# Later q k transposes, earlier W1 loads, an earlier zero row and a merged last W1 slice

### Which function is being tuned?

```python
def layer(x, wqkv, qs, ksc, wo, lg, lb, w1, b1, w2, b2):
    h = shift_token(x)                    # columns 512..1023 come from the row before, row 0 gets zeros
    q, k, v = split(h @ wqkv)             # 8 heads of 64
    q, k = l2norm(q) * qs, l2norm(k) * ksc
    q, k = rotary_xpos(q, k)
    x = x + local_attention(q, k, v) @ wo # window 512, looks back one window
    h = layernorm(shift_token(x)) * lg + lb
    a, g = split(h @ w1 + b1)             # 2730 columns each
    return x + (a * gelu(g)) @ w2 + b2

xn = layernorm(x)
s = gated_unit(xn)      # layer norm, silu(n @ W_hidden), silu(n @ W_qk), softmax of q^T k, W_out
f = layer(layer(xn, ...0), ...1)
out = x + s * silu(f)
```

### What was edited?

It does four things. The transposes of QR run one tile later in both projections, QR has two buffers, and the first rotary product is written into QR itself, to which T2 is then added. W1 slices 3 to 5 are issued before the first group's W2 rows, in the first layer at the start of its loads, in the second between the last additions of b2. The zero row of the second layer's token shift is written before the last W2 group's additions of layer 0 instead of after them. The last W1 slice has only 42 real columns (REST) of `a` and of `g`: its `g` columns are put at columns 64 to 105 of the `a` half, one product of 8 matmuls gives both, ACT reads partitions 64 to 105 of it, and PROD, bias and W2 are cut to 42 partitions.

```diff
--- before.py
+++ after.py
@@ -19,6 +19,7 @@
 WIN = 512
 HID, HIDP = 2730, 2816
 KH = HIDP // 128
+REST = HID - 128 * (KH - 1)
 GROUPS = (((0, 8), (8, 15), (15, 22)), ((0, 7), (7, 14), (14, 22)))
 EPS = 1e-5
 STAT_STEPS = (31, 47, 63)
@@ -90,7 +91,10 @@
     w1ag = np.zeros((2, KH, D, 256), f32)
     for m in range(KH):
         w1ag[:, m, :, 0:128] = w1a[:, :, m * 128:(m + 1) * 128]
-        w1ag[:, m, :, 128:256] = w1g[:, :, m * 128:(m + 1) * 128]
+        if m < KH - 1:
+            w1ag[:, m, :, 128:256] = w1g[:, :, m * 128:(m + 1) * 128]
+        else:
+            w1ag[:, m, :, 64:64 + REST] = w1g[:, :, m * 128:m * 128 + REST]
     g["w1ag"] = w1ag
     w2p = np.zeros((2, HIDP, D), f32)
     w2p[:, :HID, :] = w2
@@ -102,6 +106,7 @@
     b1g[:, :HID] = b1[:, HID:]
     tcol = lambda a, n: np.ascontiguousarray(
         a.reshape(2, n, 128).transpose(2, 0, 1).reshape(128, 2 * n))
+    b1g[:, HIDP - 64:HIDP - 64 + REST] = b1g[:, HIDP - 128:HIDP - 128 + REST]
     g["b1a_t"] = tcol(b1a, KH)
     g["b1g_t"] = tcol(b1g, KH)
     g["flg_t"] = tcol(asf(inputs["L0_ffn_ln_g"]), 8)
@@ -281,9 +286,9 @@
         self.SQ = [at("SQ0", [128, D], F32, 182), at("SQ1", [128, D], F32, 94)]
         self.QSUM = at("QSUM", [128, QKD], F32, 188)
         self.QN = [at("QN0", [128, D], BF16, 198), at("QN1", [128, D], BF16, 98)]
-        self.T1 = [at("T1a", [128, D], BF16, 200), at("T1b", [128, D], BF16, 100)]
         self.T2 = [at("T2a", [128, D], BF16, 202), at("T2b", [128, D], BF16, 102)]
-        self.QR = [at("QR0", [128, D], BF16, 204), at("QR1", [128, D], BF16, 104)]
+        self.QR = [[at("QR00", [128, D], BF16, 200), at("QR01", [128, D], BF16, 204)],
+                   [at("QR10", [128, D], BF16, 100), at("QR11", [128, D], BF16, 104)]]
 
         self.PTG = [at("PTG0", [128, 2 * 5120], BF16, 160), at("PTG1", [128, 2 * 5120], BF16, 160)]
         self.PB = [at("PB0", [128, 2, 1280], BF16, 201), at("PB1", [128, 2, 1280], BF16, 98)]
@@ -525,8 +530,8 @@
                 self.pe_qk_half(pe, 0, t - lag)
             if t < NT:
                 self.pe_qkv(pe, 0, t)
-            if 1 <= t <= NT:
-                self.pe_qk_t(pe, 0, t - 1)
+            if 2 <= t <= NT + 1:
+                self.pe_qk_t(pe, 0, t - 2)
 
     def pe_shift_t(self, pe, l, t):
         sem, T = self.sem, 16 * l + t
@@ -564,7 +569,7 @@
             pe.wait_ge(sem["qkt_ev"], T)
         for b in range(8):
             mm = pe.transpose(self.bank_bf(5)[:, b * 128:(b + 1) * 128],
-                              self.QR[l][:, b * 128:(b + 1) * 128], self.ident[:])
+                              self.QR[l][t % 2][:, b * 128:(b + 1) * 128], self.ident[:])
         mm.then_inc(sem["qkt_tp"], 1)
 
     def qk_bank(self, hf, t):
@@ -782,7 +787,10 @@
         ch = sem["dve_chain"]
         dve.wait_ge(sem["qn_done"], T + 1)
         qn = self.QN[l][:].rearrange("p (a h d) -> p a h d", a=2, d=DH)
-        t1 = self.T1[l][:].rearrange("p (a h d) -> p a h d", a=2, d=DH)
+        qr = self.QR[l][t % 2]
+        t1 = qr[:].rearrange("p (a h d) -> p a h d", a=2, d=DH)
+        if t >= 2:
+            dve.wait_ge(sem["qkt_tp"], T - 1)
         t2 = self.T2[l][:].rearrange("p (a h d) -> p a h d", a=2, d=DH)
         tab = self.TAB[:, t, :, :].rearrange("p (a f) d -> p a f d", f=2)
         for a in range(2):
@@ -796,9 +804,7 @@
                                   op=ALU.mult).then_inc(ch, 1)
         self.dc += 6
         dve.wait_ge(ch, self.dc)
-        if T >= 1:
-            dve.wait_ge(sem["qkt_tp"], T)
-        dve.tensor_tensor(self.QR[l][:], self.T1[l][:], self.T2[l][:], op=ALU.add
+        dve.tensor_tensor(qr[:], qr[:], self.T2[l][:], op=ALU.add
                           ).then_inc(sem["qr_done"], 1)
         dve.wait_ge(sem["qr_done"], T + 1)
 
@@ -808,7 +814,7 @@
         dve.memset(self.VB[:], 1.0).then_inc(sem["vb_set"], 1)
         dve.wait_ge(sem["vb_set"], 1)
         self.dve_ln_a(dve, 0)
-        for t in range(-3, NT + 1):
+        for t in range(-3, NT + 2):
             if 0 <= t < NT:
                 self.dve_qk_sq(dve, 0, t)
             if t + 4 < NT:
@@ -819,8 +825,8 @@
                 self.dve_ln_c(dve, t + 2)
             if t + 3 < NT:
                 self.dve_ln_b(dve, t + 3)
-            if t >= 1:
-                self.dve_qk_ev(dve, 0, t - 1)
+            if t >= 2:
+                self.dve_qk_ev(dve, 0, t - 2)
             if 0 <= t < NT:
                 self.dve_qk_rot(dve, 0, t)
 
@@ -1558,9 +1564,12 @@
                 pool.wait_ge(sem[f"rsh{s}"], self.rsh_val[15 - (15 - s) % 3])
         pool.wait_ge(sem["lt_tp"], 16 * (l + 1))
         pool.wait_ge(sem["wo_mm"], 32 * (l + 1))
+        if l == 0:
+            for m in range(3, 6):
+                self.pool_w1(pool, 0, m)
         for gi, (m0, m1) in enumerate(GROUPS[l]):
             self.pool_w2(pool, l, gi)
-            for m in range(m0, m1):
+            for m in range(max(m0, 3), m1):
                 if m + 3 < KH:
                     self.pool_w1(pool, l, m + 3)
             if l == 0 and gi == 1:
@@ -1580,6 +1589,14 @@
         I = 88 * l + i
         p, old = self.pair[l][i], self.before[l][i]
         pe.wait_ge(sem[f"w1_in{m % 3}"], self.w1_val(l, m))
+        if m == KH - 1:
+            pe.wait_ge(sem["prod"], 88 * l + old + 1)
+            for k in range(DT):
+                mm = pe.matmul(self.bank(2 * p + 1), self.W1[m % 3][:, k, 0:128],
+                               self.NTF[:, k, c * 512:(c + 1) * 512],
+                               start=(k == 0), stop=(k == DT - 1))
+            mm.then_inc(sem["a_mm"], 1)
+            return
         for side, done, free, b in ((1, sem["gg_mm"], sem["gelu"], 2 * p),
                                     (0, sem["a_mm"], sem["prod"], 2 * p + 1)):
             if old >= 0:
@@ -1604,8 +1621,10 @@
                     pe.wait_ge(sem["x_add"], q - 1)
                 for m in range(m0, m1):
                     i = m - m0
-                    mm = pe.matmul(self.bank(6 + c), self.PROD[:, i, t * 128:(t + 1) * 128],
-                                   self.W2[i // 4][:, i % 4, c * 512:(c + 1) * 512],
+                    rows = REST if m == KH - 1 else 128
+                    mm = pe.matmul(self.bank(6 + c),
+                                   self.PROD[0:rows, i, t * 128:(t + 1) * 128],
+                                   self.W2[i // 4][0:rows, i % 4, c * 512:(c + 1) * 512],
                                    start=(i == 0), stop=(m == m1 - 1))
                 mm.then_inc(sem["x_mm"], 1)
 
@@ -1627,7 +1646,14 @@
         m, c = self.units[i]
         if i >= 3:
             act.wait_ge(sem["prod"], I - 2)
-        act.wait_ge(sem["gg_mm"], I + 1)
+        if m == KH - 1:
+            act.wait_ge(sem["a_mm"], I + 1)
+            act.activation(self.GE[0:REST, i % 3, :],
+                           self.PS[64:64 + REST, 2 * self.pair[l][i] + 1, :], AF.Gelu,
+                           bias=self.b1g[64:64 + REST, KH * l + m:KH * l + m + 1]
+                           ).then_inc(sem["gelu"], 1)
+            return
+        act.wait_ge(sem["gg_mm"], 84 * l + i + 1)
         act.activation(self.GE[:, i % 3, :], self.bank(2 * self.pair[l][i]), AF.Gelu,
                        bias=self.b1g[:, KH * l + m:KH * l + m + 1]).then_inc(sem["gelu"], 1)
 
@@ -1643,10 +1669,11 @@
         m0 = max(g[0] for g in GROUPS[l] if g[0] <= m)
         dve.wait_ge(sem["a_mm"], I + 1)
         dve.wait_ge(sem["gelu"], I + 1)
-        dve.scalar_tensor_tensor(self.PROD[:, m - m0, c * 512:(c + 1) * 512],
-                                 self.bank(2 * self.pair[l][i] + 1),
-                                 self.b1a[:, KH * l + m:KH * l + m + 1],
-                                 self.GE[:, i % 3, :], op0=ALU.add, op1=ALU.mult
+        rows = REST if m == KH - 1 else 128
+        dve.scalar_tensor_tensor(self.PROD[0:rows, m - m0, c * 512:(c + 1) * 512],
+                                 self.PS[0:rows, 2 * self.pair[l][i] + 1, :],
+                                 self.b1a[0:rows, KH * l + m:KH * l + m + 1],
+                                 self.GE[0:rows, i % 3, :], op0=ALU.add, op1=ALU.mult
                                  ).then_inc(sem["prod"], 1)
 
     def dve_ffn(self, dve, l):
@@ -1661,6 +1688,8 @@
                         dve.wait_ge(sem[f"vgst{p}"], 16 * 8)
                 self.dve_prod(dve, l, i)
                 i += 1
+            if l == 0 and gi == 2:
+                dve.memset(self.XNH[1][0:1, 16 % 3, :], 0.0).then_inc(sem["xnh_zero"], 1)
             for t in range(NT):
                 for c in range(2):
                     q = 96 * l + 32 * gi + 2 * t + c
@@ -1686,13 +1715,13 @@
         sem = self.sem
         pe.wait_ge(sem["wqkv_in"], 16 * DT)
         pe.wait_ge(sem["prod"], 88)
-        for t in range(NT + 2):
+        for t in range(NT + 3):
             if t < NT:
                 self.pe_shift_t(pe, 1, t)
             if 1 <= t <= NT:
                 self.pe_qkv1_tile(pe, t - 1)
-            if t >= 2:
```

(16 more changed lines are left out.)

### Where does the old version spend its time?

One profiled execution on the slowest core, in us unless ns is written; L12 is line 12 of the kernel. 1 busy time (PEld: TensorE's weight loads), 2 busy tenths in 40 slices (PEclk: granted clock), 3 DMA queues, 4 the chain that ended last, 5 costly groups with the idle time before them and its releaser, 6 DMA issues.

```text
span 2508.6 us, 36428 instructions; the slowest of 8 cores (2483.7 to 2508.6 us)
## 1 busy us (share of the span) xinstructions
PE 2234.7 (89%) x11832; PEld 1030.3 (41%) x11832; DVE 1217.1 (49%) x2104; ACT 953.5 (38%) x1772; POOL 758.4 (30%) x600
## 2 busy tenths in 40 slices
PE   4787888999999899899999997989899678999998
PEld 1333334444443344344444443434444333444443
DVE  5776115778765640022324234765777651423228
ACT  3666353565643674311010112534666431010122
POOL 4111332676573374401002005036623340000100
PEclk9989999999999899999999998989999689999999
DMA  9211511000016534354531403048332424231329
GB/s 176 72 59 35 101 30 34 1 1 1 1 34 165 135 79 85 64 71 56 83 36 19 62 1 57 20 113 208 76 91 83 99 74 64 33 45 21 59 37 332
DMA packets 194771, 176.59 MB, mean 70 GB/s; under 512 B 80188, under 2 KB 153244, under 8 KB 194332
## 3 DMA queue, kind: packets, MB, share of 16 engines
q0 software_dynamic: 84368, 70.40, 19.3%
q1 hardware_dynamic: 110220, 103.85, 14.2%
HBM read 193.05 MB, written 29.36 MB: 89 GB/s over the span
## 4 chain that ended last, share of the span: by engine, by line
PE 65%; DVE 14%; issue 7%; DMA 5%; ACT 5%; POOL 2%; DVEq 0%; SPq 0%; ACTq 0%; POOLq 0%
PE PS L1588 23%; PE PS L1607 11%; PE PS L1431 7%; PE PS L1034 4%; PE PS L1002 4%; PE PS L596 3%; PE PS L953 2%; PE PS L989 2%; DMA W1s<-w1ag 2%; PE PS L1709 2%; PE PS L958 1%; ACT PB L1096 1%; DVE RMX L1250 1%; DVE TR L1247 1%; PE PS L1394 1%
## 5 line engine op out<-in xcount | busy, mean ns | idle before, releaser
L1588 PE MATMUL PS<-NTF,W1s 128*128 128x512 bf16 x2816 | 620.1, 383 | 27.2 <-DMA W1s<-w1ag 22.1
L1646 DVE SCALAR_TENSOR_TENSOR PROD<-PS,b1a,GE 128x512 bf16<-128x512 f32 x176 | 131.9, 751 | 620.6 <-PE PS L1588 479.3
L1588 PEld LDWEIGHTS PS<-NTF,W1s 128*128 128x128 bf16 x2816 | 276.9, 99 | 366.1 <-issue 42.9
L1631 ACT ACTIVATE GE<-PS,b1g 128x512 bf16<-128x512 f32 x176 | 120.7, 688 | 690.1 <-PE PS L1588 690.1
L1145 DVE TENSOR_REDUCE NM<-PS 128x1 f32<-128x640 f32 (+4 forms) x256 | 178.9, 735 | 157.5 <-PE PS L958 155.8
L1087 ACT ACTIVATE PTG<-PS 128x640 bf16<-128x640 bf16 (+4 forms) x256 | 164.1, 641 | 222.2 <-PE PS L989 221.8
L1002 PE MATMUL PS<-QK 128*128 128x512 bf16 x1024 | 246.2, 386 | 0.9 <-ACT QK L655 0.9
L1431 PE MATMUL PS<-A,WH 128*128 128x512 bf16 x1024 | 229.2, 384 | 5.4 <-DVE TR L1212 2.7
L1096 ACT ACTIVATE PB<-PS,NM 128x640 bf16<-128x640 f32 (+4 forms) x256 | 183.7, 727 | 49.4 <-DVE NM L1145 48.5
L1673 DVE TENSOR_TENSOR R<-R,PS 128x512 f32<-128x512 f32 x192 | 131.4, 687 | 143.4 <-PE PS L1607 143.4
L1607 PE MATMUL PS<-W2a,PROD 128*128 128x512 bf16 x768 | 197.0, 379 | 2.9 <-DVE R L1673 2.6
(11 more groups left out here) (167 smaller groups left out, 3041.4 us busy)
## 6 DMA issues: line engine op xcount, KB each, us to landing
W1s<-w1ag POOLq DMA_DIRECT2D x44, 512.0 KB, 5.9
VGT<-vg_scr SPq DMA_DIRECT2D x32, 512.0 KB, 5.1
XT<-x SPq DMA_DIRECT2D x16, 512.0 KB, 3.8
WH<-whag POOLq DMA_DIRECT2D x16, 512.0 KB, 8.1
R<-x SPq DMA_DIRECT2D x16, 512.0 KB, 5.8
vg_scr<-VG POOLq DMA_DIRECT2D x16, 512.0 KB, 3.6
XR<-x SPq DMA_DIRECT2D x32, 256.0 KB, 6.2
s_scr<-SO SPq DMA_DIRECT2D x32, 256.0 KB, 4.4
```

The costliest lines, as they stand in the source:

```text
L1588: mm = pe.matmul(self.bank(b), self.W1[m % 3][:, k, side * 128:(side + 1) * 128], self.NTF[:, k, c * 512:(c + 1) * 512], start=(k == 0), s ...
L1631: act.activation(self.GE[:, i % 3, :], self.bank(2 * self.pair[l][i]), AF.Gelu, bias=self.b1g[:, KH * l + m:KH * l + m + 1]).then_inc(sem[ ...
L1646: dve.scalar_tensor_tensor(self.PROD[:, m - m0, c * 512:(c + 1) * 512], self.bank(2 * self.pair[l][i] + 1), self.b1a[:, KH * l + m:KH * l ...
```

### How long did it take before?

| what | us |
|---|---|
| time, median of 3 runs | 2508.93 |
| lowest and highest run | 2506.99 and 2509.67 |
| the profiled execution's own time | 2510.12 |
| its span on the slowest core | 2508.6 |
| spans of the 8 cores | 2483.7 to 2508.6 |
| busy on the slowest core: PE / PEld / DVE / ACT / POOL | 2234.7 / 1030.3 / 1217.1 / 953.5 / 758.4 |
| mean granted TensorE clock of the 8 cores | 0.950 to 0.958 |

### What did the forecast say?

The prediction took PE to bound the kernel nearly everywhere, so PE's removed waits and work come off the end. Its terms, 32 + 9 + 9 + 11 + 14 = 75 us, gave about 2434; it predicted 2435 us, range 2418 to 2455.

### What happened to the run time?

Run time went down by 2.4%.

| what | before, us | after, us |
|---|---|---|
| time, median of 4 runs | 2508.59 | 2449.10 |
| lowest and highest run | 2506.99, 2509.67 | 2445.84, 2452.86 |
| the profiled execution's own time | 2510.12 | 2452.86 |
| its span on the slowest core | 2508.6 | 2451.3 |
| mean granted clock, lowest and highest core | 0.950, 0.958 | 0.960, 0.966 |

The ratio of after to before is 0.9764, 95% interval 0.9747 to 0.9781: 59 us less. The mean span of the eight cores fell from 2497.5 to 2442.6 us.

The account below looks back on a forecast made before the run.

Parts of the forecast that it names:

- PE's wait for QR held back the next tile's transposes: First projection: 3.2 us of PE a tile wait for QR, delaying DVE's norms; one tile later DVE sets 13.5, not 15.7.
- The term of 32 us for the first projection: First projection: later QR transposes save 2.2 us a tile for some 15 tiles, 32 us; the size trusted least.
- The second projection, 9 us: Second projection: ten tiles take 69.28 us with PE busy 61.93; 0.7 us a tile can go, 9 with the stage's ends.
- The early zero row, 9 us: Second layer's token shift: first shifted rows load during the last W2 group; of 14.3 us of XNH waits, 9 go.
- W1 slice 3 of layer 1 ahead of the W2 rows, 11 us: Second layer: slice 3's load, queued behind seven W2 rows, caused a 13.2 us wait; issued first, nearly hidden: 11 us.
- The merged last slice: Last W1 slice, both layers: 64 matmuls dropped at 0.22 us each, 14 us, with no wait behind them.
- The strongest way to a slower kernel: Feed-forward parts: denser work lowers the clock to 0.89, adding about 114 us, giving 2548; slower by over 0.2%: chance 0.01.
- 925 us of dense stretches: Feed-forward parts: some 925 us of dense stretches, the time a clock fall to 0.89 would lengthen by about 114 us.

### Why the prediction held, and which two of its terms were too large

The forecast was 2435 us, 2418 to 2455; measured were 2449.1 us. The main cause of the gain is the later transposes of QR (the rotated q and k of a tile): 35 us of the 59. The first projection ended 24.4 us sooner, and the second took 10.4 us less from its first to its last QR addition. With the late transposes and the two QR buffers alone, the first projection ended 24.9 us sooner than in the kernel before, and the mean span of the eight cores fell by 35.1 us; with the other three parts alone it fell by 22.9.

- That PE's wait for QR held back the next tile's transposes and so DVE's norms, and that DVE would then set the pace at 13.5 us a tile: shown. It came out as 13.7, 12.2 of DVE work and 1.5 of gaps. When only TensorE's order was changed, so that the next tile's transposes went ahead of the wait, with one buffer and the wait still there (2.0 us a tile), the pace was 13.8 and the stage ended 20.8 us sooner. DVE's wait for the norms had been 13.2 us in six tiles and was 1.3.
- The term of 32 us for the first projection, 2.2 us for some 15 tiles (which is 33), was too large: it measured 24.4. The pace was read from tiles in the middle and does not hold for all. Between the fourth and the thirteenth QR addition the distance fell from 141.3 to 123.4 us, 2.0 us a tile for nine tiles. The first three intervals gave only 3.0 us together: they were at 12 to 15 us already, with the `W_qk` product just beginning. The last three gave 4.1: they were at 10 to 12 us before, as the layer norm work of later tiles has run out there. The first QR came 1.3 us later.
- The second projection, 9 us: it gave 10.4 (106.0 to 95.6 us from its first to its last QR addition), with PE now the limit at 98% busy.
- The early zero row, 9 us: the distance from the last W2 group to the first QR gave 8.1. The first shifted rows are there when the last W2 group ends, and PE starts at once in place of after 8.4 us; the third tile's rows still make it wait 4.2 us, as their cast needs the first transposes.
- W1 slice 3 of layer 1 ahead of the W2 rows, 11 us: it gave 11.1. The load was on the chain for 19.3 us and is for 8.2; PE's wait there fell from 13.2 to 2.0 us. In layer 0 the waits for slices 1 and 2 stayed, 9.0 us before and 9.1 after.
- The merged last slice, "14 us, with no wait behind them": this step failed; it gave 4.0. The 64 matmuls did go, 6.9 us in each layer. But the W2 matmuls, cut to 42 rows, were taken to cost what full ones do. Each costs 0.21 us more, and 32 of them lengthened the last W2 group of layer 0 from 48.36 to 54.93 us: a net gain of 0.3 us. In layer 1 DVE's additions and final products had held PE up, so part of the price is hidden (PE's waits for the additions fell from 2.6 to 0.5 us), and 3.7 us stayed. With all 128 rows put back in these products, and nothing else, the group of layer 0 took 48.35 us again, the end of layer 1 was 2.8 us shorter, and the mean span of the cores was 10.4 us below that of the changed kernel: with the 4.0, the forecast 14. The price could have been read before: in the kernel before, each eight full `W_qk` products with one bias product of 1 row take 2.15 us, where nine full ones take 1.94.
- The strongest way to a slower kernel, a clock that falls in the dense stretches, did not come. In both kernels the granted clock is 1.00 from 1070 to 1520 and from 2080 to 2430 us, 800 us in all, and the mean of the cores rose from 0.95 to 0.96. (The forecast's 925 us of dense stretches stood beside no row.)

The two mis-sized terms, 8 and 10 us too much, account for the 14 us between forecast and measurement and some 3 us more. Of these, 0.6 us is what the other terms gave beyond their size; 1.5 is what the distances in the traces fall short of the measured gain; the rest is rounding. Both misses pointed the same way, and the time stayed in the range because that reached 20 us above the forecast.

### What carries over to other kernels?

When an in-order engine waits, ask what stands behind the wait in its list. The cost here was not PE's idle time but the independent transposes queued behind it, which fed the engine that set the pace; moving the waiting instructions behind them got 85% of that stage's gain without a buffer. Multiply a saving a tile only by the tiles that run at the pace it was read from. Cutting a contraction to its real rows saved nothing in this stream of full ones and cost a matmul's time at each product; leave zero rows in, and before such a cut look in the trace for a short product among full ones.

### What did the runs show of the hardware?

A weight load of 42 rows takes 0.09 us, those of 128 rows 0.10. On this the Trainium skill ("TensorE: Matmul & The Clock Gate", LDWEIGHTS) says that a load's time goes by its columns and not by its rows; the two durations agree. But around the load the stream of products loses 0.21 us: it has 0.42 us of idle time before it and the next one 0.23, while full-row loads start every 0.22 us under the matmuls.

The price goes with the change of the number of rows, not with a short product as such. In the kernel before, products of 1 row stand among full ones (start, us):

```profile
308.68 0.39 PE L598 MATMUL PS<-BQR,ones_r 1*128 1x512 bf16 x1
309.00 1.90 PE L596 MATMUL PS<-WQKb,AR 128*128 128x512 bf16 x8
310.83 0.39 PE L598 MATMUL PS<-BQR,ones_r 1*128 1x512 bf16 x1
```

The nine take 2.15 us, 0.21 more than nine full ones at 0.216. From one start to the next it is 0.31 us into a product of 1, 42 or 64 rows from a full one, and 0.32 from one of 1 or 42 rows back to a full one, in place of 0.22: 0.10 us at each change. Where 64 rows follow 64 rows there is next to none. These have 128 columns, and full ones of that width start every 0.06 us:

```profile
1700.27 0.23 PE L953 MATMUL PS<-KT,QT 64*128 64x128 bf16 x1
1700.43 0.23 PE L958 MATMUL PS<-mask,ident 128*128 128x128 bf16 x1
...
1704.49 0.28 PE L953 MATMUL PS<-KT,QT 64*128 64x128 bf16 x2
```

From 64 rows to 128 it takes 0.16 us; the two in one line, both of 64 rows, start 0.07 us apart. The Trainium skill ("TensorEngine Tiling (Array Packing)", Key Properties) says that a change of tiling mode drains TensorE. A drain at each change between short and full products fits these distances; which mode an instruction ran in, the trace does not show.

The mean granted clock of six tiles in the first projection was 0.89 before, 0.94 with only the order changed and 1.00 after, where 1.00 is 2.4 GHz throughout. PE's busy share was 79%, 85% and 81%. The last two paces were 13.8 and 13.7 us a tile. With only the order changed one core had 1.00 there at the pace of the seven others with 0.94, and before, cores with 0.93 took as long as others with 0.89 (139.3 to 141.3 us for nine tiles). So in that stage the clock did not set the pace.
